# The second layer norm's scaling moved from ACT to DVE in the first stage of a graph-attention and experts kernel

### Which function is being tuned?

```python
def _layernorm(x, axis=-1, eps=1e-05):
    m = jnp.mean(x, axis=axis, keepdims=True)
    v = jnp.var(x, axis=axis, keepdims=True)
    return (x - m) / jnp.sqrt(v + eps)

x = x + _L0_gnn_ref(_layernorm(x), adj, L0_gnn_W, L0_gnn_a)   # graph attention, relu
x = x + _L0_ffn_ref(_layernorm(x), L0_ffn_Wr, ...)            # shared expert + 2 of 8 routed ones
x = x + _L1_gnn_ref(adj, _layernorm(x), ...)                  # attention with a GRU cell
x = x + _L1_ffn_ref(_layernorm(x), ...)                       # 1 of 32 experts
```

### What does the change do?

The layer norm of the second half, `rows = (X - mean) * rstd`, was done by ACT as `rstd * X + shift`, after DVE had computed `shift = -mean * rstd`. Now DVE does it, as one subtract-and-multiply operation for each graph, as it already did for the first layer norm. The `shift` tile and its semaphore are gone. The whole order table is laid out anew, and `SOON` is raised from 62 to 64.

```diff
-SOON = 62
+SOON = 64
...
-        shift = sb("shift", 3, [P, GT])
...
-            def shift1(g):
+            def normal1(g):
                 finished(dve, S["rstd1"], g)
-                vacated(dve, S["xn1"], g, 3)
                 _, _, mom, _, rstd = moments_of["1"]
-                nc.vector.scalar_tensor_tensor(shift[g % 3][:], mom[g % 3][:, 0], -1.0, rstd[g % 3][:], ALU.mult,
-                                               ALU.mult).then_inc(S["shift1"], 1)
+                for t in range(GT):
+                    last = nc.vector.tensor_scalar(R.rows[:, GT * g + t, :], X[:, GT * g + t, :], mom[g % 3][:, 0, t:t + 1],
+                                                   rstd[g % 3][:, t:t + 1], ALU.subtract, ALU.mult)
+                last.then_inc(S["xn1"], 1)
...
             in_turn({**A_ORDER, **first}, {
...
-                "xn": normal, "shift1": shift1, "close": close, "take_score": take_score, "top_score": top_score, "invert": invert,
+                "xn": normal, "xn1": normal1, "close": close, "take_score": take_score, "top_score": top_score, "invert": invert,
...
-            def normal1(g):
-                finished(act, S["shift1"], g)
-                rstd = moments_of["1"][4]
-                for t in range(GT):
-                    last = nc.scalar.activation(R.rows[:, GT * g + t, :], X[:, GT * g + t, :], ACT.Identity, bias=shift[g % 3][:, t:t + 1],
-                                                scale=rstd[g % 3][:, t:t + 1])
-                last.then_inc(S["xn1"], 1)
-
...
-                              "take_gain": take_gain, "xn1": normal1, "take_xnt1": take_xnt1, "round_weight": round_weight})
+                              "take_gain": take_gain, "take_xnt1": take_xnt1, "round_weight": round_weight})
```

Of the order table, every row from the fifth group on, and some from the third on, has new numbers. These rows show the kind of change:

```diff
-    "rstd1": "2673 3093 4012 4995 5955 6461 7847 8221 9211 10091 11103 11609 12599 13501 14535 14909",
-    "shift1": "2844 3273 4213 5295 6197 6595 8027 8391 9355 10216 11304 11794 12724 13626 14671 15034",
-    "xn1": "2890 3415 4377 5437 6261 6637 8091 8431 9423 10359 11328 11858 12752 13688 14695 15058",
+    "rstd1": "2670 3152 3819 4666 5850 6730 7742 8490 9370 10646 11394 12252 13000 13770 14804 15310",
+    "xn1": "2813 3301 3957 4934 6014 6870 7932 8615 9547 10799 11549 12443 13161 13895 14935 15435",
...
-    "logits": "3342 3817 4833 5889 6869 7217 8543 9019 9881 10809 11856 12246 13202 14076 15029 15392",
+    "logits": "3081 3569 4377 5259 6367 7193 8200 9007 9895 11067 11817 12849 13451 14300 15203 15703",
...
-    "scatter0": "- 5449 - 8441 - - - 11213 - - - - - - - -",
+    "scatter0": "- 5454 - 8226 - - - 10998 - - - - - - - -",
...
-    "scatter29": "- - - - - - - 15811 - - - - - - - -",
+    "scatter29": "- - - - - - - 15816 - - - - - - - -",
+    "scatter30": "- - - - - - - 15948 - - - - - - - -",
+    "scatter31": "- - - - - - - 16080 - - - - - - - -",
```

More of the change, by code:

```diff
@@ L417, in phase_a @@
             closed stats halves moments var rstd xn xnt_ps xnt wh_ps wh score_ps scaled score neg_max prob inv prob_t_ps prob_t
-            mixed gain x1 stats1 halves1 moments1 var1 rstd1 shift1 xn1 xnt1_ps xnt1 logit_ps
+            mixed gain x1 stats1 halves1 moments1 var1 rstd1 xn1 xnt1_ps xnt1 logit_ps
             top0 eq0 key0 index0 hot0 rest top1 eq1 key1 index1 hot1 both rank base placed row own ranked slots w_high w_low""")
```

### Where does the old version spend its time?

The page is one execution under the profiler, slowest core; times in us unless marked ns, Lnnn a source line. Parts: engine busy times, 40 slices in busy tenths (PEclk is TensorE's granted clock), DMA queues, the critical chain, the costliest instruction groups (busy, mean ns, idle before and its releaser), DMA issues. The chain is left out here.

```text
span 992.4 us, 15050 instructions
## 1 busy us (share of the span) xinstructions
PE 875.1 (88%) x4559; PEld 721.0 (73%) x4559; DVE 801.4 (81%) x2272; ACT 611.9 (62%) x1326; POOL 382.4 (39%) x377
## 2 busy tenths in 40 slices
PE   4888884798989999999998056999999999999997
PEld 3767773676778888888876045788888888888875
DVE  6699974789978878778875368899999999987773
ACT  2887883676656766666665135566666666666533
POOL 2148886677701111111110667575444633100000
PEclk9799885899999999999999558899999999999999
DMA  7478643111426766767662522111111110000000
GB/s 233 157 248 297 236 150 135 40 49 46 167 67 239 245 243 236 248 252 248 243 236 101 157 63 65 44 48 38 44 54 44 56 39 25 12 12 22 12 12 22
DMA packets 68753, 121.16 MB, mean 122 GB/s; under 512 B 9536, under 2 KB 42880, under 8 KB 63680
## 3 DMA queue, kind: packets, MB, share of 16 engines
q1 hardware_dynamic: 54096, 61.12, 17.9%
q0 software_dynamic: 13808, 57.69, 17.8%
q10 hardware_dynamic: 768, 1.38, 0.5%
HBM read 78.74 MB, written 41.42 MB: 121 GB/s over the span
## 5 line engine op out<-in xcount | busy, mean ns | idle before, releaser
L1420 POOL DMA_INDIRECT c_pick<-routed_rows,slot x128 | 132.2, 1033 | 86.3 <-DVE X L1456 52.0
L1185 DVE TENSOR_TENSOR r_h_l<-r_hidden,r_h_h 128x512 fp32r<-128x512 f32 x220 | 152.3, 694 | 9.4 <-ACT r_h_h L1125 2.2
L373 POOL DMA_INDIRECT sorted_rows<-rows,index x128 | 133.3, 1041 | 40.4 <-issue 36.5
L1119 ACT ACTIVATE r_hidden<-r_ps_h,r_bias 128x512 f32<-128x512 f32 x156 | 107.3, 688 | 62.7 <-PE r_ps_h L1051 58.3
L1177 DVE CAST r_h_h<-r_hidden 128x512 fp32r<-128x512 f32 x204 | 88.2, 432 | 48.7 <-ACT r_hidden L1119 48.6
L1754 ACT ACTIVATE c_hidden_h<-c_ps_u 128x512 fp32r<-128x512 f32 x128 | 76.1, 595 | 80.1 <-PE c_ps_d L1796 63.9
L1025 POOL DMA_INDIRECT r_w<-expert_rows,r_fetch x39 | 40.8, 1047 | 216.7 <-PE r_ps_y L1051 215.8
L1635 DVE SCALAR_TENSOR_TENSOR c_hidden_l<-c_ps_u,c_hidden_h 128x512 fp32r<-128x512 f32 x128 | 87.3, 684 | 22.3 <-ACT c_hidden_h L1754 21.4
L1434 POOL TENSOR_TENSOR c_rstd<-c_var,nhalf 128x4 f32<-128x4 f32 x32 | 35.3, 1103 | 154.7 <-DVE c_var L1502 154.5
L1049 PE MATMUL r_ps_h<-r_x_h,r_w 128*128 128x512 f32 x156 | 67.9, 435 | 2.3 <-DVE r_x_l L1171 1.7
L1119 ACT ACTIVATE r_hidden<-r_ps_h,b1s 128x512 f32<-128x512 f32 x64 | 44.0, 689 | 34.4 <-PE r_ps_h L1051 25.4
(11 more groups left out here) (328 smaller groups left out, 2498.9 us busy)
## 6 DMA issues: line engine op xcount, KB each, us to landing
sorted_rows<-a_no_rows SPq DMA_DIRECT2D x16, 624.0 KB, 5.0
r_rows<-sorted_rows SPq DMA_DIRECT2D x39, 256.0 KB, 4.3
routed_rows<-r_y SPq DMA_DIRECT2D x39, 256.0 KB, 4.0
expert_rows<-a_parts SPq DMA_DIRECT2D x16, 512.0 KB, 4.2
a_x_new<-x SPq DMA_DIRECT2D x16, 256.0 KB, 3.0
a_adj<-adj SPq DMA_DIRECT2D x16, 256.0 KB, 3.2
a_raw<-L_ffn_Wp SPq DMA_DIRECT2D x16, 256.0 KB, 3.1
c_adj<-adj SPq DMA_DIRECT2D x16, 256.0 KB, 3.0
```

Of the source, the lines that this page charges most:

```text
L373: pool.indirect_dma_start(self.sorted, bass.IndirectOffsetOnAxis(ap=self.index[:, k, b:b + 1], axis=0), self.rows[:, b, :], None).then_inc ...
L1119: nc.scalar.activation(hidden[k % NH][:], ps_h[k % NH][:], ACT.Gelu, bias=by).then_inc(gelu_done, 1)
L1185: nc.vector.tensor_tensor(h_l[k][:], hidden[(FC * n + c) % NH][:], h_h[k][:].bitcast(F32), ALU.subtract).then_inc(h_low, 1)
L1420: pool.indirect_dma_start(pick[g % 2][:, n, :], None, R.routed, bass.IndirectOffsetOnAxis(ap=R.slot[:, GT * g + t, n % K0:n % K0 + 1], axis=0)
```

### What were the times without the change?

| what | us |
|---|---|
| median of 3 runs | 993.06 |
| lowest and highest | 989.98, 997.52 |
| profiled execution, own time | 994.18 |
| its span | 992.4 |
| DVE busy over the span | 801.4 |
| ACT busy over the span | 611.9 |
| PE busy over the span | 875.1 |
| POOL busy over the span | 382.4 |

### What happened to the run time?

The kernel needs nearly the same time, 0.47% more.

| | median us | lowest, highest | ratio to before, 95% interval |
|---|---|---|---|
| before, 20 runs | 993.98 | 987.82, 1002.81 | |
| after, 20 runs | 998.10 | 990.53, 1004.56 | 1.0047 [1.0027, 1.0068] |

The kernel became slower by 0.47%, some 4.7 us. The profiled execution of after took 992.48 us, with a span of 990.7 us: it is one of the quickest of its kernel, so what follows is read from the first stage, and whole times are taken from the timed runs alone.

The account below looks back on a forecast made before the run. The prediction took DVE and ACT as near their limit in the first stage, which POOL's scatters end. Scatters of 2.7 us and 1.5 us of DVE, against under 1 us saved, made about 4 us: 993 to 997 us, range 987 to 1007.

Parts of the forecast that it names:

- The direction and the size: Whole kernel: about 4 us slower, 997 us; chances 0.09 for faster, 0.75 for within 1%, 0.16 for slower.
- DVE's added time as a sum of rows: First stage, DVE: 64 subtract-and-multiply operations at 17.8 us, less 2.5 us of shifts, so DVE gains 15.3 us.
- Two more scatters, 2.7 us on the engine that ends the stage: First stage's end, POOL: 64 scatters instead of 62 add 2.7 us, and nothing comes back in later stages.
- DVE's share on the path, 1.5 us: First stage, 70 to 120 us: 5 us land on 2.15 us idle; 1.5 us of the remaining 3 lengthen the path.
- The shorter chain of one group: First stage, each group: 1.65 us on ACT becomes some 1.1 us on DVE, saving under 1 us at the end.
- ACT's relief: First stage's middle, rival: ACT holds it up; 26.3 us freed start scatters 10 us earlier, about 982 us; faster: 0.09.

### Why was the prediction right, and where its sum was not?

The main cause of the 4.7 us, as far as the runs show it, is the time that the change adds on DVE in the first stage, where that engine had little idle time left. In the old order of steps this is shown: with the scaling left on ACT and 64 operations of 18.0 us put on DVE, whose results no step waits for, the kernel took 1.0092 [1.0060, 1.0123] of before, and the move to DVE alone, 15.9 us more on it, took 1.0085 [1.0046, 1.0123]. Each us on DVE cost about half a us, and the other half did not come out in the time. In the new order, which is part of the change, the timed runs point the same way and the traces don't; that stays open (end of this section).

- **The direction and the size.** The prediction said 4 us slower, within 1%: 997 us. It was 998.1 us and a ratio of 1.0047 [1.0027, 1.0068]. That held.
- **DVE's added time as a sum of rows.** The prediction priced the moved operations by the first layer norm's, 17.8 us for 64, less 2.5 us of shifts. They took 18.1 us in the changed kernel. That term held.
- **Two more scatters, 2.7 us on the engine that ends the stage.** This step failed. With two more scatters and nothing else the kernel before took 0.9992 [0.9958, 1.0026] of its time, so at most 2.6 us more, and the changed kernel without them took 1.0032 [1.0000, 1.0064]. They did shift the experts' first matmul in the kernel before, from 178.85 to 180.75 us. But the prediction ended its sum at the first stage's end and said that nothing comes back later. Something does: the routed experts wait until all 128 scatters have landed, PE stood 2.85 us for that in the kernel before, and the chain of 128 is no longer when two of them change sides. With the two scatters added PE did not wait there, and the routed experts' first matmul started at 277.23 us, 0.66 us later than before.
- **DVE's share on the path, 1.5 us.** This step failed too, by 3.2 us the other way. The prediction took the 50 us with 2.15 us of idle time for the only tight stretch and let one third of the load count there, less what is idle elsewhere. Measured, the move alone costs 8.4 us (0.0085 x 994), and the whole change, with the new order, 4.7 us. From 20 us to the end of the groups' work (PE's last router product, at 168.1 us before and 173.2 us after) DVE went from 120.77 to 134.09 us of work and gave only 8.2 of its 27.3 us of idle time for it; the other 19.1 us stayed idle. The shorter chain of one group, from which the prediction took under 1 us, is not seen: with the move alone the groups' work ended at 174.5 us.
- **ACT's relief.** The prediction gave it as the strongest way to a faster kernel, 982 us. It brought nothing that can be seen: the move, which frees 26.3 us of ACT, costs 0.53 us for each us on DVE (8.4 of 15.9), and the pure load, which frees none, 0.51 (9.1 of 18.0). The Trainium skill, in "Perfetto Trace Analysis", section "Optimizing Scalar/DVE Operations", says that where DVE is saturated, work may be moved from it to Scalar. The change goes the other way, and the run with the move alone agrees with the page: with DVE 89% busy from 45 to 145 us, moving 15.9 us onto it cost 8.4 us.
- **The new order.** It gives back part of what the move costs, 1.0085 to 1.0047, with intervals that overlap. It is bound to the engine: with the scaling on ACT in the new order the kernel took 1.0223 [1.0178, 1.0268].

So the total was right by luck, because two terms erred in opposite directions: 2.7 us of which nothing was seen, and 1.5 us in place of about 4.7. That the experts' first matmul came 4.70 us later in the profiled pair and the timed runs became 4.7 us longer is chance as well. At the routed experts' first matmul the pair was only 1.46 us apart (276.57 and 278.03 us), and the rest of the changed kernel's execution was 3.2 us shorter.

Open is how this runs inside the new order. With 13.3 us of other DVE work left out (the low parts of the expert weights and the mask of the attention), the changed kernel came back to 0.9994 [0.9963, 1.0025], and with the same data and the time put back it took 1.0035 [1.0003, 1.0067]. The profiled execution of the first, though, shows the experts' first matmul at 183.64 us, no earlier than the change's 183.55 us. The executions traced were not typical ones: 998.29 us beside a median of 994.48 us there, 992.48 us beside 998.10 us for the change. Whether DVE's time or the places of the steps weighs more there, the traces and the timed runs don't agree on.

### What carries over to other kernels?

How much room an engine that is 90% busy in a stage still has can't be read from a sum of its idle times: here, in the old order, half of each us put on it came out in the time, and freeing a less busy engine (ACT, 83% busy) by more than that paid for nothing. A stage's end moved by a barrier counts only as far as the next stage isn't waiting for something else; look for the next wait across the border (here for the scattered rows) before adding it to the sum. An order table tuned for one engine's durations has to be judged together with the engine.

### What did the runs show that was not expected?

The later stages differ between executions by more than the change is worth, in code that no run touched. The routed experts' stores, first to last, took 239.5 us in the kernel with only the scaling moved to DVE, in the old order:

```profile
L1001 SPq DMA_DIRECT2D routed_rows<-r_y x39: 319/320/320, 305.2 to 544.7; - x39
```

In the kernel before with 64 more operations on DVE, whose results nothing reads, they took 247.8 us:

```profile
L1014 SPq DMA_DIRECT2D routed_rows<-r_y x39: 319/319/320, 308.6 to 556.4; - x39
```

The columns after the count are the issue's shortest, median and longest time in ns, and the first and last start in us. The span of one profiled execution therefore says little about a change of 5 us: the span of after, 990.7 us, is shorter than that of before, 992.4 us, while 20 timed runs of each say the opposite.
